# Joined bias and residual, a tail split over three engines, and second-product units spread over 17 tiles

**Trace summary.** The page is one execution under the profiler, slowest core; times in us unless marked ns, Lnnn a source line. Parts: engine busy times, 40 slices in busy tenths (PEclk is TensorE's granted clock), DMA queues, the critical chain, the costliest instruction groups (busy, mean ns, idle before and its releaser), DMA issues.

```text
span 1447.6 us, 36201 instructions; the slowest of 8 cores (1394.8 to 1447.6 us)
## 1 busy us (share of the span) xinstructions
PE 1102.3 (76%) x11113; PEld 795.7 (55%) x11113; DVE 888.9 (61%) x1757; ACT 697.8 (48%) x1730; POOL 229.4 (16%) x243
## 2 busy tenths in 40 slices
PE   0587889898888987611899875559999999997641
PEld 0364667666666754311876663346767777777210
DVE  0048877778877777420277653337777777774766
ACT  0144545454454443100966553336666666665644
POOL 3010111101111011044000542000000000001342
PEclk9999988899988885655999998779999999998866
DMA  9970220101111046032868999997777777778996
GB/s 155 198 180 1 60 59 31 45 31 45 42 51 43 30 88 117 15 127 61 182 118 132 164 200 175 168 159 130 133 133 132 133 133 133 132 133 152 220 220 195
DMA packets 45994, 168.46 MB, mean 116 GB/s; under 512 B 9584, under 2 KB 10736, under 8 KB 37616
## 3 DMA queue, kind: packets, MB, share of 16 engines
q0 software_dynamic: 26560, 126.79, 48.9%
q1 hardware_dynamic: 19248, 39.35, 9.1%
HBM read 227.89 MB, written 27.13 MB: 176 GB/s over the span
## 4 chain that ended last, share of the span: by engine, by line
PE 47%; DVE 23%; issue 11%; DMA 8%; ACT 4%; another core or an unknown queue 3%; ACTq 2%; DVEq 1%; SPq 1%; POOL 0%; POOLq 0%
PE p L940 18%; DVE y L1098 8%; PE p L961 8%; PE p_misc L455 3%; DVE nmax L587 3%; DMA ones<-ones_bf 3%; PE p_misc L437 3%; PE p_f L344 2%; DMA wring<-w_steps 2%; PE p_f L352 2%; DVE p_s L583 2%; PE p_av L414 2%; PE p_pt L398 2%; DVE probT L551 2%
## 5 line engine op out<-in xcount | busy, mean ns | idle before, releaser
L1022 ACT ACTIVATE ht<-p,b1t 128x128 f32 x736 | 270.7, 373 | 249.6 <-PE p L940 204.7
L1098 DVE TENSOR_TENSOR y<-p,y 128x1024 f32<-128x1024 f32 x208 | 251.5, 1223 | 186.2 <-PE p L961 174.1
L528 ACT ACTIVATE prob<-p_s,nmax 128x384 bf16<-128x384 f32 x256 | 146.2, 576 | 238.4 <-DVE nmax L587 238.4
L961 PE MATMUL p<-wo,ht 128*128 128x512 bf16 x896 | 227.7, 382 | 12.1 <-DVE y L1098 8.9
L940 PE MATMUL p<-xgT_a,wring 128*128 128x128 bf16 x2048 | 155.4, 225 | 71.7 <-DMA wring<-w_steps 49.9
L940 PEld LDWEIGHTS p<-xgT_a,wring 128*128 128x128 bf16 x2048 | 135.9, 101 | 113.4 <-issue 73.9
L1086 DVE COPY wcopy<-wring 128x1024 bf16 x368 | 131.9, 424 | 107.1 <-PE p L940 79.2
L940 PE MATMUL p<-xgT_a,wcopy 128*128 128x128 bf16 x2048 | 125.1, 222 | 14.3 <-issue 10.5
L587 DVE TENSOR_REDUCE nmax<-p_s 128x1 f32<-128x384 f32 x256 | 130.0, 550 | 0.1
L583 DVE TENSOR_TENSOR p_s<-p_s,masks_sb 128x256 f32<-128x256 f32 (+1 forms) x256 | 101.3, 442 | 44.8 <-PE p_s L382 32.1
L961 PEld LDWEIGHTS p<-wo,ht 128*128 128x128 bf16 x896 | 77.4, 98 | 92.8 <-issue 34.4
(11 more groups left out here) (138 smaller groups left out, 1415.5 us busy)
## 6 DMA issues: line engine op xcount, KB each, us to landing
wring<-w_steps POOLq DMA_DIRECT2D x64, 1024.0 KB, 14.7
xn<-x_own SPq DMA_DIRECT2D x16, 512.0 KB, 4.7
x_scratch<-xn SPq DMA_DIRECT2D x16, 512.0 KB, 2.7
wo<-wo_pairs POOLq DMA_DIRECT2D x16, 512.0 KB, 18.6
y<-bo POOLq DMA_DIRECT2D x16, 512.0 KB, 49.4
xb<-beta SPq DMA_DIRECT2D x16, 512.0 KB, 12.9
xg_scratch<-x1b SPq DMA_DIRECT2D x23, 256.0 KB, 30.2
xg<-xg_scratch SPq DMA_DIRECT2D x23, 256.0 KB
```

The lines of the kernel that those rows point to most:

```text
L528: e.activation(t_prob[:, p0:p0 + W3], p_s[m0][:, 0:W3], AF.Exp, bias=t_nmax[:, m0:m0 + 1], accum_out=t_den[:, d0:d0 + 1]).then_inc(s_ex, 1)
L961: mm = e.matmul(p_y[u % 2][:, half * 512:(half + 1) * 512], piece(2 * g + i2, t), t_wo[:, c0:c0 + 512], start=(i2 == 0), stop=(i2 == 1))
L1022: e.activation(h_out, p_win(n), AF.Gelu, bias=b_in).then_inc(s_gel, 1)
L1098: e.tensor_tensor(y, p_y[u % 2], y, op=ALU.add).then_inc(s_ya, 1)
```

**Old kernel.**

| what | before |
|---|---|
| time, median of 3 | 1433.46 us |
| profiled execution: its time, span of its slowest core | 1449.2 us, 1447.6 us |
| spans of the 8 cores | 1394.8 to 1447.6 us |
| TensorE busy / VectorE busy / ScalarE busy | 76% / 61% / 48% |
| 900 to 1000 us: TensorE busy, clock, DMA share, GB/s | 60.31 us, 0.81, 0.95, 158 |
| 1100 to 1200 us: TensorE busy, clock, DMA share, GB/s | 97.01 us, 1.00, 0.74, 129 |
| 1340 to 1380 us: VectorE, ScalarE busy, DMA share, GB/s | 31.52 us, 25.73 us, 0.99, 216 |
| add of a unit (DVE, line 1098) | 208 times, mean 1223 ns |
| weight copy on VectorE (line 1086) | 368 times, mean 424 ns |
| accumulating DMA of `bo` into `y` | 16 of 512 KB, median 49.4 us to landing |
| broadcast of beta into `xb` | 16 of 512 KB, median 12.9 us to landing |

**Reference program.**

```python
x = L0_attn_x
x = _layernorm(x + attention(x))            # local causal attention, 16 heads, eps 1e-5
# second layer, on the normalized x:
router_logits = x @ Wr.T
expert_idx = argmax(softmax(router_logits))
for e in range(8):
    inter += mask_e * gelu(x @ W1[e] + b1[e])     # 1024 -> 4096, one expert per token
y = inter @ Wo + bo + x                           # 4096 -> 1024
out = (y - mean(y)) * rsqrt(var(y) + 1e-12) * gamma + beta
x = _layernorm(x + out)                           # eps 1e-5
```

**Change tried.** During attention, GpSimd adds beta to each x1 tile in SBUF by an accumulating DMA (after the bf16 copy and the transposes), and the scratch tensor holds x1 + beta (`d_xe`). The first unit of each tile adds a row vector bo - beta, made once, in place of a plain copy, so `y` gets bo + x1 with no `bo` DMA. In the tail `xb` is a plain gather of x1 + beta into a buffer for each of the 16 tiles, begun in step 30; there is no beta broadcast and no wait for a free buffer. The small mean scalings move to GpSimd, ScalarE's square no longer waits for them, and two of three final normalizations move to ScalarE. A step's eight units follow tiles 1, 2, 4, 5, 7, 10, 13 and 16 instead of tiles 1, 1, 2, 3, 4, 5, 5 and 6, and VectorE's weight copies are mixed among its adds.

```diff
@@ attention
-            e.wait_ge(s_x1, t + 1)
-            e.dma_start(d_x1[t * 128:(t + 1) * 128, :],
+            e.wait_ge(q_bt[b], 16 * (t // 2 + 1))
+            e.dma_start(d_xe[t * 128:(t + 1) * 128, :],
                         t_xn[:, b * C:(b + 1) * C]).then_inc(q_sp[b], 16)
...
+                e.wait_ge(s_xc, u + 1)
+                e.wait_ge(s_xtp, 2 * u + 2)
+                e.dma_start(t_xn[:, b * C:(b + 1) * C], bcast_src(d_bet, 0, C),
+                            accum_op=ALU.add).then_inc(q_bt[b], 16)
@@ steps
-    units_after = (0, 2, 1, 1, 1, 2, 1, 0)
+    units_after = (0, 1, 1, 0, 1, 1, 0, 1, 0, 0, 1, 0, 0, 1, 0, 0, 1, 0, 0, 0, 0, 0, 0)
...
-            if s in (9, 10):
-                for t in range(8 * (s - 9), 8 * (s - 8)):
-                    e.wait_ge(s_ya, 3 * 16 + t + 1)
-                    e.dma_start(t_y[:, t * C:(t + 1) * C], bcast_src(d_bo, 0, C),
-                                accum_op=ALU.add).then_inc(q_y[t], 16)
...
         if g == 0:
-            e.tensor_copy(y, p_y[u % 2]).then_inc(s_ya, 1)
+            e.tensor_tensor(y, p_y[u % 2], t_y[:, 15 * C:16 * C], op=ALU.add
+                            ).then_inc(s_ya, 1)
...
             if has_units(s):
-                for i in range(8):
-                    ffn_add(e, s, i)
-                for d in range(NAC, NDYN):
-                    ffn_copy(e, s, d, woff, addr)
+                d = NAC
+                for k in range(NP):
+                    for i in range(sum(units_after[:k]), sum(units_after[:k + 1])):
+                        ffn_add(e, s, i)
+                    while d < NDYN and d <= k - 2:
+                        ffn_copy(e, s, d, woff, addr)
+                        d += 1
@@ tail, GpSimd
+        for i in range(NTT + 3):
+            if i < NTT:
+                e.wait_ge(s_ya, NU + i + 1)
+                e.tensor_scalar(t_st2[:, i * 8 + 1:i * 8 + 2], t_st2[:, i * 8:i * 8 + 1],
+                                -1.0 / C, None, op0=ALU.mult).then_inc(s_m1, 1)
+            if 1 <= i <= NTT:
...
+                if on_scalar(i - 1):
...
+                                    op0=ALU.mult).then_inc(s_mb, 1)
+            if i >= 3:
+                ffn_store(e, i - 3, row_top)
...
+    def on_scalar(t):
+        return t % 3 != 2
...
+    def ffn_xe(e, t, row_top):
         e.indirect_dma_start(
-            t_xb[:, b * C:(b + 1) * C], None,
-            d_x1, IndirectOffsetOnAxis(ap=t_perm[:, t:t + 1], axis=0),
-            bounds_check=row_top, oob_is_err=True, compute_op=ALU.add
-        ).then_inc(q_xb[b], 16)
+            t_xb[t][:], None,
+            d_xe, IndirectOffsetOnAxis(ap=t_perm[:, t:t + 1], axis=0),
+            bounds_check=row_top, oob_is_err=True).then_inc(q_xb[t], 16)
@@ tail, ScalarE
+            if i >= 2 and on_scalar(i - 2):
...
+                e.activation(y, y, AF.Identity, scale=t_st2[:, t * 8 + 7:t * 8 + 8],
+                             bias=t_st2[:, t * 8 + 6:t * 8 + 7]).then_inc(s_fa, 1)
...
-        e.wait_ge(s_mean, t + 1)
-        e.activation(t_junk[:], t_y[:, t * C:(t + 1) * C], AF.Square,
-                     bias=t_st2[:, c0 + 1:c0 + 2],
+        e.wait_ge(s_sum, n_sum)
+        e.activation(t_junk[:], t_y[:, t * C:(t + 1) * C], AF.Square, scale=float(-C),
+                     bias=t_st2[:, c0:c0 + 1],
```

More of the change, by code:

```diff
@@ L37 @@
 NXG = 4
-NXB = 6
 NTAB = 38
@@ L69, in build_program @@
     d_out = nc.dram_tensor("out", [TCORE, C], F32, kind="ExternalOutput").ap()
-    d_x1 = nc.dram_tensor("x1_scratch", [TCORE, C], F32, kind="Internal").ap()
+    d_xe = nc.dram_tensor("xe_scratch", [TCORE, C], F32, kind="Internal").ap()
     d_xg = nc.dram_tensor("xg_scratch", [NP * 128, C], BF16, kind="Internal").ap()
@@ L168, in build_program @@
     q_zero = sem("q_zero")
+    q_bt = [sem("q_bt0"), sem("q_bt1")]
     q_w = [sem(f"q_w{i}") for i in range(4)]
@@ L255, in attn_sync @@
                 e.wait_ge(q_sp[b], 16 * (t // 2 + 1))
-                e.wait_ge(s_xtp, 2 * t + 2)
-                e.wait_ge(s_xc, t + 1)
                 e.dma_start(t_xn[:, b * C:(b + 1) * C],
@@ L644, in build_program @@
     ht = at("ht", [128, 4 * PIECE * 2], U8)
+    xga_at = cursor[0]
     t_xga = at("xgT_a", [128, 16 * C], BF16)
@@ L650, in build_program @@
     t_y = at("y", [128, NTT * C], F32)
+    xgb_at = cursor[0]
     t_xgb = at("xgT_b", [128, 7 * C], BF16)
@@ L688, in build_program @@
     t_gam = at("gam_bc", [128, C], F32)
-    t_xb = at("xb", [128, NXB * C], F32)
+    xb_at = ([RING + 4096 * i for i in (1, 2, 3)] + [xga_at + 4096 * i for i in range(4)]
+             + [RING + 4096 * i for i in (4, 5, 6, 7)] + [xga_at + 4096 * i for i in (4, 5, 6, 7)]
+             + [xgb_at])
+    t_xb = [nc.alloc_sbuf_tensor_at(f"xb{t}", [128, C], F32, offset=xb_at[t])
+            for t in range(NTT)]
     t_junk = nc.alloc_sbuf_tensor_at("junk", [128, C], BF16, offset=RING + 2 * STEPW)
@@ L712, in build_program @@
     q_y = [sem(f"q_y{t}") for t in range(NTT)]
-    q_bt = [sem(f"q_bt{i}") for i in range(NXB)]
-    q_xb = [sem(f"q_xb{i}") for i in range(NXB)]
+    q_bo = sem("q_bo")
+    q_xb = [sem(f"q_xb{t}") for t in range(NTT)]
+    s_bo = sem("s_bo")
     q_o = sem("q_o")
@@ L733, in build_program @@
     s_sq = sem("s_sq")
-    s_out = sem("s_out")
+    s_mb = sem("s_mb")
+    s_fa = sem("s_fa")
+    s_fv = sem("s_fv")
     NU = 16 * 14
     copies_after = (1, 3, 4, 6)
-    units_after = (0, 2, 1, 1, 1, 2, 1, 0)
+    units_after = (0, 1, 1, 0, 1, 1, 0, 1, 0, 0, 1, 0, 0, 1, 0, 0, 1, 0, 0, 0, 0, 0, 0)
     def xg_tile(j):
@@ L782, in ffn_sync @@
         e.dma_start(t_ids[:], tok_rows).then_inc(q_ids, 16)
+        e.dma_start(t_y[:, 15 * C:16 * C], bcast_src(d_bo, 0, C)).then_inc(q_bo, 16)
+        e.dma_start(t_y[:, 14 * C:15 * C], bcast_src(d_bet, 0, C)).then_inc(q_bo, 16)
         e.wait_ge(q_sc, 16 * NTT)
@@ L798, in ffn_sync @@
         e.dma_start(t_gam[:], bcast_src(d_gam, 0, C)).then_inc(q_vec, 16)
[L799 to L806, removed]
     def ffn_gpsimd(e):
@@ L845, in ffn_gpsimd @@
[L845 to L850, removed]
-        e.wait_ge(q_o, 16 * NTT)
-    def ffn_x1(e, t, row_top):
-        b = t % NXB
-        e.wait_ge(q_bt[b], 16 * (t // NXB + 1))
+        e.wait_ge(s_hm, NP * 30 + NE)
+        wait_copies(e, 31)
+        for t in range(3):
+            ffn_xe(e, t, row_top)
+        e.wait_ge(s_hm, NP * 31 + NE)
@@ new lines, in ffn_gpsimd @@
+        for t in range(3, 7):
+            ffn_xe(e, t, row_top)
+        wait_copies(e, 32)
+        for t in range(7, 11):
+            ffn_xe(e, t, row_top)
+        e.wait_ge(s_hm, NP * 32)
+        for t in range(11, NTT):
+            ffn_xe(e, t, row_top)
+        for i in range(NTT + 3):
[4 more added lines that the diff above has]
+            if 1 <= i <= NTT:
+                c0 = (i - 1) * 8
+                e.wait_ge(s_z2, i)
+                e.tensor_scalar(t_st2[:, c0 + 5:c0 + 6], t_st2[:, c0 + 4:c0 + 5],
+                                -1.0 / C, None, op0=ALU.mult).then_inc(s_m2, 1)
+                if on_scalar(i - 1):
+                    e.wait_ge(s_m2, i)
+                    e.wait_ge(s_r2, i)
+                    e.tensor_scalar(t_st2[:, c0 + 6:c0 + 7], t_st2[:, c0 + 7:c0 + 8],
+                                    t_st2[:, c0 + 5:c0 + 6], None,
+                                    op0=ALU.mult).then_inc(s_mb, 1)
+            if i >= 3:
+                ffn_store(e, i - 3, row_top)
@@ L856, in ffn_x1, with n_scalar @@
+        e.wait_ge(q_o, 16 * NTT)
+    def on_scalar(t):
+        return t % 3 != 2
+    def n_scalar(t):
+        return t - t // 3
+    def ffn_xe(e, t, row_top):
         e.indirect_dma_start(
-            t_xb[:, b * C:(b + 1) * C], None,
-            d_x1, IndirectOffsetOnAxis(ap=t_perm[:, t:t + 1], axis=0),
-            bounds_check=row_top, oob_is_err=True, compute_op=ALU.add
-        ).then_inc(q_xb[b], 16)
+            t_xb[t][:], None,
+            d_xe, IndirectOffsetOnAxis(ap=t_perm[:, t:t + 1], axis=0),
+            bounds_check=row_top, oob_is_err=True).then_inc(q_xb[t], 16)
@@ L879, in ffn_store @@
     def ffn_store(e, t, row_top):
-        e.wait_ge(s_out, t + 1)
+        if on_scalar(t):
+            e.wait_ge(s_fa, n_scalar(t) + 1)
+        else:
+            e.wait_ge(s_fv, t // 3 + 1)
         e.indirect_dma_start(
@@ L908, in ffn_tensor @@
                 ffn_window(e, s, k, wring[:, c0:c0 + 2048].bitcast(BF16))
-                if has_units(s):
-                    for i in range(sum(units_after[:k]), sum(units_after[:k + 1])):
-                        ffn_unit(e, s, i)
+                ffn_units(e, s, k)
             for d in range(NDYN):
@@ L918, in ffn_tensor, with ffn_units @@
                 ffn_window(e, s, NE + d, t_wc[(NDYN * s + d) % NWC])
+                ffn_units(e, s, NE + d)
         for t in range(NTT):
             ffn_last_unit(e, t)
+    def ffn_units(e, s, k):
+        if has_units(s):
+            for i in range(sum(units_after[:k]), sum(units_after[:k + 1])):
```

(61 more changed lines are left out.)

**Outcome.** New time over old: 0.9467, so faster.

| what | before | after |
|---|---|---|
| median | 1433.24 us (4 runs: 1429.94 to 1439.0) | 1366.35 us (4 runs: 1358.26 to 1437.21) |
| ratio | | 0.9467, 95% interval 0.9375 to 0.956 |
| profiled execution: its time, span of its slowest core | 1449.2 us, 1447.6 us | 1360.74 us, 1359.2 us |
| spans of the 8 cores | 1394.8 to 1447.6 us | 1314.5 to 1359.2 us |

The runs of 1437.21 us (one die at a clock of 0.79) and of 1371.96 us count as slow, and slow runs are left out of every ratio here and of the means over several executions. The ratio says 76 us, with 63 to 90 us as its interval (1433.24 x 0.0533, 0.044 and 0.0625). The two profiled spans differ by 88 us, because the profiled execution of before was one of its longer ones.

The account below looks back on a forecast made before the run. Limits: the DMA queue from about 840 to 960 us, TensorE with VectorE's adds in steady steps, VectorE in the tail. Gains of 40 + 15 + 16 less 3, 68 us, gave 1366 us, range 1338 to 1398 us.

Parts of the forecast that it names:

- The main cause: About 840 to 960 us: without the `bo` transfers in the DMA queue, TensorE's last two stops go, 40 us gained.
- The spread: Steady steps: spread units let VectorE's adds hide behind windows, 0.6 us in some 24 steps, 15 us gained.
- The tail: Tail of 106 us: VectorE loses two thirds of output passes, small operations and the `xb` wait, 16 us gained.
- The pace: Tail: VectorE's 5.1 us a tile shrinks, and ScalarE becomes about as long, some 4.7 us a tile.
- What attention lost: Attention: beta DMAs lengthen the way between x tiles, but engines have time in hand; 0 to 5 us lost.
- The gathers' stop: About 840 to 960 us: the x1 gathers and TensorE's stop for weights behind them remain.
- The way to end slower: Late VectorE copies, 2 us in 28 steps, gathers taking freed queue time, attention delayed: 1445 us; slower by over 0.5%, chance 0.04.

Follow-up runs that it names:

- the four experiments: Changed kernel with units clustered, 1376.46 us; with `bo` by DMA, 1407.54 us; with both, 1418.26 us. Kernel before with spread units and mixed copies alone, 1419.96 us.

**Why the prediction was right, and which of its terms were mis-sized.**

**The main cause.** The kernel became 76 us faster by the ratio of the times, and the largest part, 41 to 45 us, is the removal of the 16 accumulating DMAs that added `bo` to `y`. They stood in the one software queue ahead of the expert weights of the next steps, and TensorE stopped twice for weights. With these DMAs alone put back, the middle of the kernel (steps 2 to 31, mean of the 8 cores) took 587.6 us against 542.7 us, and two stops of 20.58 and 17.52 us came back. The prediction gave this 40 us, from the stops of 20.9 and 17.1 us before. The two steps in which they were queued, of 40.9 and 38.1 us, became 18.6 and 17.2 us, 43.2 us less on the slowest cores. The stops are 38 of that; 2 us are matmuls behind them at the lower clock of 1.2 GHz (granted clock 0.50, 16 in 1.87 us against 0.89 us), 1 us the spread of the units (with the units packed again the steps took 18.3 and 18.2 us), and the other 2 us are further waits and slow matmuls right behind the stops. The mechanism and the place were right, and the term was 1 to 5 us small.

That such an addition shares a queue with the weights is no accident: the Trainium skill, "DMA: Bandwidth & Descriptors", section "SWDGE vs HWDGE vs iDMA", says that accumulating and casting transfers can be issued by GpSimd alone. The traces agree in so far as the weight loads, the x1 gathers and the `bo` additions all are on the one software queue.

**The spread was mis-sized.** Spreading the second-product units over the tiles of a step was given 15 us, 0.6 us in some 24 steps. The prediction counted 17.3 us of TensorE work in a step of 18.5 us, but took off half of the 1.2 us because VectorE, with eight adds and eleven copies, came close to that too. This reading was wrong by its own rows: eight adds of 1.223 us and eleven copies of 0.424 us are 14.4 us, 3 us short. The step came to 17.34 us, the TensorE count itself, 1.1 us less than the 18.42 us before (slowest cores). VectorE was busy for 77.3 us of 100, 13.4 us of a step, and it still waited for TensorE for 48.9 us in 250 us. So VectorE never was the limit as a sum. It was in the chain before only since eight adds of 1.22 us, 9.8 us, had to follow units packed behind tiles 1 to 6 of 23. With the units put back there, and VectorE's copies behind the adds, the middle lengthened by 18.8 us and VectorE's add had 25.8% of the chain again. In whole spans (mean of the 8 cores, mean over executions) the spread is worth 12 to 16 us, so the 15 us came out nearly right from a gain per step that was too small; against the larger gain stand some 2 us lost in the two steps where the gathers of x1 are queued.

The Trainium skill, "TensorE: Matmul & The Clock Gate", section "Wait — 56ns, not 53.3ns?", gives 55.6 ns for a warm matmul (at the full clock) of 128 columns and 215.7 ns for one of 512. By these, as an estimate, the 184 and 32 of them in a step are 17.1 us, and the trace agrees with 17.34 us a step.

**The tail was right in size.** Predicted: 16 us off; measured: 16.2 us, 102.9 to 86.7 us, and 86.3 us with the packed units and the `bo` DMAs both back. The pace was forecast at 4.7 us a tile for VectorE and ScalarE alike. The mean distance from one last add of VectorE to the next fell from 5.64 us (84.6 us over 15, slowest core) to 4.22 us (63.3 us over 15); ScalarE made 29 squares, 14.5 tiles, in 65 us, 4.5 us a tile. Both are faster than forecast, and the gain of 1.42 us in 15 distances, 21 us, is partly lost behind the last add, so that the 16 us came out by two misses that largely cancel. ScalarE has become the limit, as foreseen: it waited 1.2 us in 65 us. Its output pass takes 1226 ns where VectorE's takes 804 ns. On the DMA side, with no beta broadcast and with plain early gathers, the last stretch has a DMA share of 0.33, where a stretch of the old tail had 0.99. How much of the 16 us comes from there and how much from the new sharing of the work was not tried.

**What attention lost stays open.** The prediction allowed 0 to 5 us for adding beta there, and counted 3. GpSimd's wait for the next x tile grew from 106.4 to 179.0 us on core 2, but the first add of step 2 came at 708.0 us against 711.8 us (means of the 8 cores, one execution each), less than the cores differ among themselves. Against this, with the packed units and the `bo` DMAs both back the kernel was 13.8 us faster than before in whole spans, while its tail was 16.6 us shorter. This would fit a loss of some 3 us, but is near the scatter.

**The gathers' stop stayed**, as predicted: the two steps in which the accumulating gathers of x1 are queued took 26.7 and 30.1 us, and now take 27.0 and 29.9 us.

**The sum.** In whole spans the kernel gained 74 us: 44.8 from the queue, 15.5 from the spread and 13.8 from the tail less whatever attention lost. The prediction had 40, 15 and 13, 68 us. The parts of the two profiles give more, 63 us in the middle and 16 us in the tail, because the profiled execution of before was some 9 us longer than its mean. The ratio, 76 us with its interval of 63 to 90 us, holds all of these. That the median, 1366.35 us, lies on the predicted figure is partly chance; the ratio puts the kernel some 10 us lower.

**The way to end slower did not come.** The prediction's strongest case for it asked for copies that reach a step's last tiles 2 us too late, for gathers that take the freed queue time, and for a delay in attention. TensorE's waits for VectorE's copies have no row in the steady steps, and the gathers' two steps kept their length; for the delay in attention see above.

**What to carry to other kernels.**

When TensorE stops for a load, look at what stands ahead of that load in the same queue, and add up the bytes of a step. An accumulating DMA of a constant can often be folded into an operand that an engine reads anyway; here the first copy of each sum became an add at the same 1.225 us.

An engine can be in the chain with a busy share of only 72% (VectorE in the steady steps before), when its work comes in bursts. Add up both engines' work over a whole step: here the sums were 17.3 us and 14.4 us, and with the bursts moved apart the step came down to the longer one.

Whether gains add is read from whole spans over several executions, not from one profile of each kernel: here one profile of each gave 4 us of overlap, and the spans of all executions gave none that stands out of the scatter.

**What the runs showed of the hardware that was not expected.**

The two dies reach the second layer at different times. Before, the sixteenth of the 23 transposed tiles was copied out at 672.0 to 676.8 us on cores 0 to 3 and at 693.0 to 702.8 us on cores 4 to 7; after, at 689.2 to 695.5 us and 667.0 to 675.4 us. Cores 4 to 7 were the later ones in all 11 executions of the kernel before and in all 18 of the four experiments, by 8 to 30 us (medians of a die's spans), and cores 0 to 3 in both of the changed kernel, by 22 and 24 us. The kernels of the experiments differ little from the changed one, so the kernel is hardly what decides; the changed kernel was run at another time, and what decides was not tried. The difference is more than the whole tail part of the change gained, so a comparison of one and the same core in two profiles would have misled: core 5 came to its first add at 727.5 us before and at 690.0 us after.

The loads of ScalarE registers from SBUF show it in the kernel before, first on core 5, then on core 0 (minimum, median and maximum in ns, then first and last start in us):

```profile
L996 ACTq TENSOR_LOAD <-b_off x15: 840/868/1723, 649.1 to 673.2; - x15
```

```profile
L996 ACTq TENSOR_LOAD <-b_off x15: 273/280/539, 639.9 to 645.7; - x15
```

The same 15 loads take 24 us on one core and 6 us on the other. In the kernel after, cores 0 and 2 of the late die had medians of 280 and 286 ns for these loads and were late all the same, and so was core 6 before with 280 ns, so the loads are a sign and not the whole cause; the cause was not tried.
